# Row pair 0's two halves read x's chunks side by side, and x's mean is subtracted on ScalarE

### What does this kernel compute?

```python
# x, h: (8192, 128); adj: (8192, 8192); W: (128, 128)
def L0(x, adj, h):
    return 0.9 * (adj @ x) + 0.1 * h

def L1(values, adj, W, b):
    fc = values @ W + b
    d = jnp.sum(adj, axis=1)
    dis = 1.0 / (jnp.sqrt(d) + 1e-8)
    return (adj * dis[:, None] * dis[None, :]) @ fc

x = layernorm(x + L0(x, adj, h))
out = layernorm(x + L1(x, adj, W, b))
```

### What does the change do?

In row pair 0 the steps now alternate between the halves, (half 0, chunk 0), (half 1, chunk 0), (half 0, chunk 1) and so on, so that a new chunk of x is wanted every second step. Row pair 1 is ordered by hand: half 0's chunks 1 to 7, three of half 1's, half 0's known block, the rest of half 1's, and its known block. VectorE only sums x's rows and sets the column of ones; ScalarE scales the sums and subtracts the mean with one activation for each of the eight slices of a chunk. x's loads go on both queues, two quarters on each, and the loads of the weights and the bias come later in SyncE's queue. Visits that end close together have their epilogues at least 8 batches apart. In the epilogues that end before the first MID visit needs `normed`'s tile, the part to be stored is written to that tile and not to `h_in`'s, so that `h_in` is loaded again as soon as it has been read.

```diff
--- before.py
+++ after.py
@@ -39,8 +39,9 @@
 PART = 10
 BIAS = 11
 SPLIT_Y = 12
-STORE_PART = 12
+STORE_PART = 11
 LOAD_H = 14
+SPACING = 8
 
 
 MID_SUM = 2
@@ -75,7 +76,15 @@
 
 
     visits, steps = [], []
-    for i in range(chunks):
+
+
+    visits += [(FIRST, i, half) for i in range(2) for half in range(2)]
+    steps += [(half, c, False) for c in range(chunks) for half in range(2)]
+    light = list(range(1, chunks))
+    steps += [(2, c, False) for c in light] + [(3, c, False) for c in light[:3]] + [(2, 0, True)]
+    steps += [(3, c, False) for c in light[3:]] + [(3, 0, True)]
+
+    for i in range(2, chunks):
         for half in range(2):
             first = len(visits)
             visits.append((FIRST, i, half))
@@ -133,15 +142,22 @@
     first_end = end_batch[ended[FIRST][-1]]
     END = TOTAL + LAST_STORE + 1
 
+
+    begin_last = dict(enumerate(end_batch))
+    for u, v in zip(ended[FIRST], ended[FIRST][1:]):
+        begin_last[v] = max(end_batch[v], begin_last[u] + SPACING)
+
     def due(kind, n, stage):
 
-        return [rank[v] for v in ended[kind] if end_batch[v] + stage == n]
+        return [rank[v] for v in ended[kind] if begin_last[v] + stage == n]
 
 
 
     firsts_before = [sum(end_batch[u] <= first_batch[v] for u in ended[FIRST]) for v in ended[MID]]
     mid_behind_first = {m: before - 1 for m, before in enumerate(firsts_before)
                         if m == 0 or before > firsts_before[m - 1]}
+
+    FIRST_IN_H = min(behind for behind in mid_behind_first.values())
 
     def place(v):
         return 2 * visits[v][1] + visits[v][2]
@@ -158,7 +174,14 @@
                 free.append((last_bank[v], (LAST, rank[v])))
 
     def bank(v):
-        return rank[v] % 2 if visits[v][0] == FIRST else MID_BANK if visits[v][0] == MID else last_bank[v]
+        if visits[v][0] == FIRST:
+            return MID_BANK if rank[v] == 2 else rank[v] % 2
+        return MID_BANK if visits[v][0] == MID else last_bank[v]
+
+    def new_x(n):
+
+        c = n // (2 * PER_CHUNK) + 1
+        return c if n % (2 * PER_CHUNK) == 1 and c < CHUNKS else None
 
     def by_vector(n):
         return n % 2 == 0
@@ -211,6 +234,7 @@
         normed1 = nc.alloc_sbuf_tensor_at("normed1", [P, TILES, F], F32, offset=tiles_at + (PARTS + 1) * ROWS * 4)
         y_full = sb("y_full", [P, YC * FULLS, F])
         x_sum = sb("x_sum", [P, 2, SLICES])
+        x_shift = sb("x_shift", [P, 2, SLICES])
         acc_sb = sb("acc_sb", [P, TILES, P])
         resid = sb("resid", [P, TILES, F])
         h_in = sb("h_in", [P, TILES, F])
@@ -236,8 +260,12 @@
         side = psum("side", [P, ROWS])
 
 
-        part = h_in[:, :, :].rearrange("p t f -> p (t f)")
+
         mid_part = normed[:, :, :].rearrange("p t f -> p (t f)")
+
+        def part_of(e):
+            return mid_part if e < FIRST_IN_H else h_in[:, :, :].rearrange("p t f -> p (t f)")
+
 
         last_acc = [acc_sb, acc_sb1]
         last_nat = [nat[:, :, :], side[:, :].rearrange("p (t f) -> p t f", f=F)]
@@ -264,7 +292,8 @@
         eps_ready = sem("eps_ready")
         x_summed = sem("x_summed")
         x_shifted = sem("x_shifted")
-        x_centred = sem("x_centred")
+        x_shift_ready = sem("x_shift_ready")
+        x_ones = sem("x_ones")
         x_full_ready = sem("x_full_ready")
         x_high = sem("x_high")
         x_low = sem("x_low")
@@ -336,35 +365,29 @@
         def _(sp):
             load_x(sp, (0, 1), 0)
             load_adj(sp, (0, 1), 0)
+            load_x(sp, (0, 1), 1)
+            load_adj(sp, (0, 1), 1)
+            load_adj(sp, (0, 1), 2)
             sp.dma_start(w_sb[:, :], w).then_inc(const_loaded, 16)
             sp.dma_start(b_sb[:, :], b.rearrange("(a n) -> a n", a=1).to_broadcast((P, F))).then_inc(const_loaded, 16)
-            load_x(sp, range(QUADS), 1)
-            load_adj(sp, (0, 1), 1)
-            load_x(sp, range(QUADS), 2)
-            load_adj(sp, (0, 1), 2)
-            load_x(sp, range(QUADS), 3)
             for n in range(TOTAL):
                 if n % PER_CHUNK == PER_CHUNK - 1:
                     q = n // PER_CHUNK + RING
                     if q < LOADS:
                         sp.wait_ge(turned_ready, n + 1)
                         load_adj(sp, (0, 1), q)
-                    if q + 1 < CHUNKS:
-                        load_x(sp, range(QUADS), q + 1)
+                if new_x(n) and new_x(n) + 1 < CHUNKS:
+                    load_x(sp, (0, 1), new_x(n) + 1)
             for t in range(2):
                 sp.wait_ge(out_stored[t], LOAD * (BLOCKS // 2))
 
         @block.vector
         def _(dve):
-            def centre(c):
+            def sum_x(c):
                 dve.wait_ge(x_loaded[c], LOAD)
                 nc.vector.tensor_reduce(x_sum[:, c % 2, :], x_raw[:, c, :, :], AX_X, ALU.add).then_inc(x_summed, 1)
                 dve.wait_ge(x_summed, c + 1)
-                nc.vector.scalar_tensor_tensor(x_raw[:, c, :, :],
-                                               x_sum[:, c % 2, :].unsqueeze(2).to_broadcast((P, SLICES, F)), -1.0 / F,
-                                               x_raw[:, c, :, :], ALU.mult, ALU.add).then_inc(x_shifted, 1)
-                dve.wait_ge(x_shifted, c + 1)
-                nc.vector.memset(x_raw[:, c, :, F - 1], 1.0).then_inc(x_centred, 1)
+                nc.vector.memset(x_raw[:, c, :, F - 1], 1.0).then_inc(x_ones, 1)
 
             def low_of_psum(n):
                 t = n % SLOTS
@@ -426,9 +449,10 @@
                 dve.wait_ge(x1T_copied, e + 1)
                 dve.wait_ge(pre_ready, e + 1)
                 turned_x1 = acc_sb[:, :, :].rearrange("f s (a r) -> f a s r", a=QUADS)
-                into = part.rearrange("f (a s r) -> f a s r", a=QUADS, s=TILES)
+                into = part_of(e).rearrange("f (a s r) -> f a s r", a=QUADS, s=TILES)
                 if first_known[ended[FIRST][e]] is None:
-                    nc.vector.tensor_copy(into, turned_x1).then_inc(part_summed, 1)
+                    nc.vector.tensor_copy(into, side[:, :].rearrange("f (s a r) -> f a s r", a=QUADS,
+                                                                     s=TILES)).then_inc(part_summed, 1)
                 else:
                     dve.wait_ge(multiplied, end_batch[ended[FIRST][e]])
                     nc.vector.tensor_tensor(into, acc[2 + e % 2][:, :].rearrange("f (a s r) -> f a s r", a=QUADS, s=TILES),
@@ -497,12 +521,11 @@
                     last_scales(f)
 
             nc.vector.memset(eps_sb[:, :], LN_EPS).then_inc(eps_ready, 1)
-            centre(0)
-            centre(1)
+            sum_x(0)
             for n in range(TOTAL):
                 turn(n)
-                if n % PER_CHUNK == PER_CHUNK - 1 and 2 + n // PER_CHUNK < CHUNKS:
-                    centre(2 + n // PER_CHUNK)
+                if new_x(n):
+                    sum_x(new_x(n))
                 beside(n)
             for n in range(TOTAL, END):
                 beside(n)
@@ -510,7 +533,16 @@
         @block.scalar
         def _(act):
             def prepare(c):
-                act.wait_ge(x_centred, c + 1)
+                act.wait_ge(x_summed, c + 1)
+                nc.scalar.activation(x_shift[:, c % 2, :], x_sum[:, c % 2, :], ACT.Copy,
+                                     scale=-1.0 / F).then_inc(x_shift_ready, 1)
+                act.wait_ge(x_shift_ready, c + 1)
+                for s in range(SLICES):
+                    last = nc.scalar.activation(x_raw[:, c, s, 0:F - 1], x_raw[:, c, s, 0:F - 1], ACT.Identity,
+                                                bias=x_shift[:, c % 2, s:s + 1])
+                last.then_inc(x_shifted, 1)
+                act.wait_ge(x_shifted, c + 1)
+                act.wait_ge(x_ones, c + 1)
                 view = x_raw[:, c, :, :].rearrange("p (k s) f -> p k s f", s=BATCH)
                 full, split = x_of(c)
                 nc.scalar.copy(full, view[:, :, 0, :]).then_inc(x_full_ready, 1)
@@ -538,7 +570,7 @@
                     act.wait_ge(fc_done, e)
                     act.wait_ge(part_summed, e)
                 nc.scalar.activation(acc_sb[:, :, :].rearrange("f s (a r) -> f s a r", a=QUADS),
-                                     acc[e % 2][:, :].rearrange("f (a s r) -> f s a r", a=QUADS, s=TILES),
+                                     acc[bank(ended[FIRST][e])][:, :].rearrange("f (a s r) -> f s a r", a=QUADS, s=TILES),
                                      ACT.Copy, scale=by_row[:, 0:1]).then_inc(acc_copied, 1)
 
             def last_column(e):
@@ -562,6 +594,8 @@
                 mids = sum(end_batch[v] <= end_batch[ended[FIRST][e]] for v in ended[MID])
                 if mids > 0:
                     act.wait_ge(mid_stored, 16 * mids)
+                elif e > 0:
+                    act.wait_ge(part_stored, 16 * e)
                 for t in range(TILES):
                     last = nc.scalar.activation(normed[:, t, :], nat[:, t, :], ACT.Identity,
```

(37 more changed lines are left out.)

### Where does the old version spend its time?

The page is one execution under the profiler, slowest core; times in us unless marked ns, Lnnn a source line. Parts: engine busy times, 40 slices in busy tenths (PEclk is TensorE's granted clock), DMA queues, the critical chain, the costliest instruction groups (busy, mean ns, idle before and its releaser), DMA issues.

```text
span 1685.7 us, 17286 instructions
## 1 busy us (share of the span) xinstructions
PE 1591.4 (94%) x5984; PEld 1109.1 (66%) x5984; DVE 1228.4 (73%) x1361; ACT 741.0 (44%) x1098; POOL 1315.8 (78%) x664
## 2 busy tenths in 40 slices
PE   2688999999999999999999999999999999998895
PEld 1455667776777777777777777777767777665563
DVE  4978888878676666656585767767766767988885
ACT  2345555444444443434353444434334434555554
POOL 3788999888777677666687878777877777898886
PEclk9799999999999999999999999999999999998987
DMA  9999999999999999999999999999999999999991
GB/s 239 226 274 317 301 316 326 300 283 291 266 260 263 248 247 245 224 235 227 223 275 268 291 259 314 270 288 243 284 259 248 279 276 265 323 338 278 287 280 45
DMA packets 441462, 450.09 MB, mean 267 GB/s; under 512 B 17184, under 2 KB 435232, under 8 KB 441376
## 3 DMA queue, kind: packets, MB, share of 16 engines
q1 hardware_dynamic: 219648, 213.81, 51.5%
q10 hardware_dynamic: 211744, 210.00, 49.4%
q0 software_dynamic: 9984, 25.18, 5.2%
HBM read 438.44 MB, written 10.49 MB: 266 GB/s over the span
## 4 chain that ended last, share of the span: by engine, by line
PE 81%; DVE 8%; DMA 6%; issue 2%; POOL 1%; SPq 1%; ACT 1%; ACTq 0%; POOLq 0%; DVEq 0%
PE acc L829 37%; PE acc L820 23%; PE acc L841 18%; DMA adj_in<-in_adj_dram 5%; DVE turned L384 4%; DVE x_raw L363 1%; POOL low L672 1%; PE acc L804 1%; SPq L331 1%; PE nat L874 1%; DMA x_raw<-in_x_dram 1%; DVE turned_ps L389 1%; DVE bn L409 0%; PE side L868 0%; ACT high L529 0%
## 5 line engine op out<-in xcount | busy, mean ns | idle before, releaser
L672 POOL TENSOR_TENSOR low<-turned,high 128x1024 fp32r<-128x1024 f32 (+1 forms) x400 | 1171.8, 2947 | 315.1 <-ACT high L529 313.6
L384 DVE STREAM_TRANSPOSE turned<-adj_in 128x1536 f32<-128x1536 f32 (+1 forms) x400 | 814.1, 2035 | 348.6 <-PE acc L841 300.7
L529 ACT CAST high<-turned 128x1024 fp32r<-128x1024 f32 (+1 forms) x400 | 505.8, 1264 | 810.1 <-PE acc L829 490.1
L829 PE MATMUL acc<-high,x_split 128*128 128x512 f32 x1728 | 606.9, 466 | 3.9 <-ACT high L529 3.8
L829 PEld LDWEIGHTS acc<-high,x_split 128*128 128x128 f32 x1728 | 332.7, 194 | 209.4 <-issue 113.5
L829 PE MATMUL acc<-high,y_split 128*128 128x512 f32 x1344 | 429.2, 427 | 0.0
L820 PE MATMUL acc<-turned,x_full 128*128 128x512 f32 x576 | 304.7, 611 | 67.1 <-DVE turned L384 66.9
L829 PEld LDWEIGHTS acc<-high,y_split 128*128 128x128 f32 x1344 | 252.7, 188 | 103.3 <-issue 48.8
L841 PE MATMUL acc<-low,x_split 128*128 128x512 f32 x864 | 282.8, 394 | 3.7 <-POOL low L672 3.7
L820 PE MATMUL acc<-turned,y_full 128*128 128x512 f32 x448 | 229.5, 594 | 0.0
L841 PE MATMUL acc<-low,y_split 128*128 128x512 f32 x672 | 226.6, 391 | 0.1
(11 more groups left out here) (66 smaller groups left out, 510.0 us busy)
## 6 DMA issues: line engine op xcount, KB each, us to landing
adj_in<-in_adj_dram SPq DMA_DIRECT2D x400, 512.0 KB, 9.0
adj_in<-in_adj_dram ACTq DMA_DIRECT2D x400, 512.0 KB, 11.4
resid<-in_x_dram POOLq DMA_DIRECT2D x64, 64.0 KB, 6.9
h_in<-in_L_gnn_h_dram POOLq DMA_DIRECT2D x64, 64.0 KB, 6.7
part_scratch<-h_in POOLq DMA_DIRECT2D x16, 256.0 KB, 6.9
part_in<-part_scratch POOLq DMA_DIRECT2D x16, 256.0 KB, 6.9
out_dram<-normed POOLq DMA_DIRECT2D x64, 64.0 KB, 5.9
x_raw<-in_x_dram SPq DMA_DIRECT2D x30, 128.0 KB, 11.5
```

The lines of the kernel that those rows point to most:

```text
L384: nc.vector.transpose(turned[t][:, 0:m, :].rearrange("p s (g r) -> p s g r", r=QUAD), view[:, k * BATCH:k * BATCH + m, :, :]).then_inc(tur ...
L529: nc.scalar.copy(high[:, n % HIGHS, parts, :], turned[t][:, 1:1 + parts.stop, :]).then_inc(high_ready, 1)
L672: nc.gpsimd.tensor_tensor(low[t][:, 1:1 + parts.stop, :], turned[t][:, 1:1 + parts.stop, :], high[:, n % HIGHS, parts, :].bitcast(F32), AL ...
L829: last = nc.tensor.matmul(to, split[:, k * SPLITS + s, u, :], high[:, n % HIGHS, s, :], start=False, stop=False)
```

### How long did it take before?

| | before |
|---|---|
| median of 3 runs | 1689.64 us |
| the profiled execution's own time | 1687.45 us |
| its span | 1685.7 us |
| granted clock, mean | 0.978 |
| TensorE matmuls busy | 1591.4 us (94%) |
| VectorE busy | 1228.4 us (73%) |
| ScalarE busy | 741.0 us (44%) |
| GpSimd busy | 1315.8 us (78%) |
| moved by DMA | 450.09 MB, 267 GB/s |
| VectorE's share of the chain of waits | 8% |

### What was predicted before the run?

VectorE's queue bound the first 160 us; transfers were to bound it next, at about 132 us. Of these 28 us 8 were taken off: 1689.6 - 20 = 1670 us, between 1660 and 1682.

### Did it help?

Faster: a run takes 1.5% less time than it did.

The changed kernel takes 1667.47 us (median of 4 runs, 1660.35 to 1671.56), the kernel before 1690.97 us (median of 4, 1688.75 to 1693.49): a ratio of 0.9847, 95% interval 0.9825 to 0.987, or 23.5 us between the medians (which by themselves divide to 0.9861, inside the interval). The profiled executions differ by less, 1687.45 and 1669.25 us, with spans of 1685.7 and 1667.4 us.

The account below looks back on a forecast made before the run.

Parts of the forecast that it names:

- Where the time is won: First 160 us: TensorE is starved; from 240 us it never idles, so what is won before then shows in the end.
- The sum: Whole kernel: 1689.6 - 20 = 1670 us, expected between 1660 and 1682 us; faster 0.88.
- The new bound: Row pair 0: transfers of 37.7 MB at 308 GB/s take 122 us, with the start about 132 us instead of 160.
- the change takes the 28.8 us off VectorE: VectorE's queue ahead of the transposes: eight subtractions of the mean, 28.8 us, go to ScalarE, which has room.
- The 22.3 us wait for x: VectorE's queue waits 22.3 us for x, which comes on one queue only; the change spreads it over two.
- The 8 us taken off: Deduction from the 28 us gain: x's short packets, ScalarE's hold, late weights and bias, and transfer-bound steps afterwards.
- x's short packets: x's loads: one of the costs within the 8 us deduction, given no size of its own.
- ScalarE's hold: ScalarE's subtraction: each chunk holds up the next cast by an estimated 4 us; part of the 8 us deduction.
- The steps afterwards: After the early stretch: transfer-bound steps of 6.7 us against 6.2 us, part of the 8 us deduction.
- The way to the other side: Slower case: waits for y, two epilogues clogging queues, broken cast chain; 35 us lost against 20 gained, 1705 us; chance 0.06.

Follow-up runs that it names:

- the old order with both helpers: The kernel before, in its old order, with ScalarE subtracting the mean and x's loads on both queues: 1679.98 us, ratio 0.9923.

### Why was the prediction right in its sum and wrong on the subtraction?

The main cause of the 23.5 us is the alternating order together with x on two queues: with these two, and VectorE still subtracting the mean, the kernel took 1669.1 us, ratio 0.9854, where the whole change has 0.9847. By the start of row pair 1's first block VectorE is 26.3 us ahead. Of these, 11.2 us are won before its first block, which no longer stands behind chunk 1 of x (it starts at 13.03 us where it was 24.19), and 15.1 us over the 16 steps of row pair 0, in which a chunk of x is wanted only every second step. The order alone (with the weights early) took 1680.74 us, and nearly all of its lead was the earlier start; two queues alone, in the old order, took 1686.71 us. The order makes x needed at half the rate, and the two queues let it arrive at that rate.

- **Where the time is won: right.** The prediction said that TensorE starves in the first 160 us and never idles after 240 us, so that what is won early shows in the end. The changed kernel leads by 72 matmul records at 240 us, 18.8 us at 3.82 records a microsecond, and its profiled execution is 18.2 us shorter.
- **The sum: right.** It forecast 1670 us and the median is 1667.47 us. Row pair 0's 16 steps, 352 records, were to end at about 132 us before any deduction; at 140 us the changed kernel has 354 records, where the one before had 275.
- **The new bound: the pace was right, the bound is not settled.** Transfers were to set the pace at 308 GB/s; a chunk takes 14.6 us for 4.7 MB, 323 GB/s. But between 21 and 129 us VectorE never waits for adj. It waits for x, in a loop of about 10 us of landing and 4.3 us of preparation, after which ScalarE issues its half of the next load. GpSimd was put at 6.9 us a step; with VectorE subtracting it measured 14.6 us for two steps, 7.3 a step, when it didn't wait, and so is a limit of equal size, which the prediction listed and didn't weigh. Which of the three would have to give way first was not tested.
- **The step that failed: "the change takes the 28.8 us off VectorE".** The prediction named the subtraction first and largest among the causes. Undone alone in the changed kernel, it moved nothing that can be told from noise (1669.1 against 1667.47 us): with a chunk wanted every second step VectorE had room for it. In the old order it did count, though for less than 28.8 us: ScalarE's subtraction put alone into the kernel before won 9 us, and a step with x went from 12.4 to 11.0 us. In its steps with x VectorE then waited 16 us, where it had waited 4, for x out of SyncE's queue, which carried all of x. With x on two queues besides, the step was 9.7 us and the kernel took 1679.98 us, and there GpSimd was busy 39.9 of 40 us.
- **The 22.3 us wait for x: taken for a cost of the steps.** 18.2 of the 22.3 us lie before the first block (3.8 us for chunk 0 and 14.4 for chunk 1), and only 4.1 us in the steps with x. The change removes the 14.4 us by its order, since only chunk 0 is summed ahead of the first block.
- **The 8 us taken off: right in size, not in make-up.** They were to cover x's short packets, ScalarE's hold, the late weights, and slower steps afterwards. For the late weights alone 8.7 us were measured: with them early the kernel took 1658.75 us, ratio 0.98 (0.9782 to 0.9818), though only 5.9 us of it are seen by the end of row pair 0. The first matmul waited for the bias until 28.5 us, ScalarE had no free `high` buffer and VectorE stopped for ten, and the transfers ran at 256 GB/s between 28 and 44 us where they ran at 324 with early weights. That the whole deduction came to 8 us is luck as far as the runs show: x's short packets and ScalarE's hold have no run of their own.
- **The steps afterwards: misread.** They were to take 6.7 us where they took 6.2. The 6.2 us came from 283 records between 160 and 240 us, which hold a step with twice the matmuls; by VectorE's transposes the 16 steps of row pair 1 took 6.9 us each before. In the changed kernel they took 7.3 us, so 6 of the 26 us were given back; but with VectorE subtracting again they took 6.9 us, and with the weights early 7.0 us, so the loss isn't a steady one, and what makes it is open.
- **The way to the other side: did not come about.** Two epilogues in a row were to clog the queues. TensorE waited 3.7 us once, between 110 and 240 us, for the low part of y, and the kernel was not slower.
- **The clock is not the cause.** The granted clock in the first 100 us was 0.86 before and 0.98 after, and 141 records took TensorE 52.38 us where 229 took 66.12 us. But it was idle for the other 47.6 us before, and from 40 to 82 us the chain of waits was VectorE's alone.

### What carries over to other kernels?

Before crediting a relief of one engine, work out what each queue and engine has to do in the same step, since a second limit of nearly the same size may stand right behind the first: the subtraction's 28.8 us of VectorE were worth 9 us alone. Look also at when a wait falls: most of the 22.3 us wait for x stood before the first block, and what removed it was to ask for one chunk there in place of two. Spreading a one-time job over twice as many steps lowers the demand on every engine and queue in a step, where moving it from one engine to another lowers one and raises another. A small load that gates the first matmul belongs ahead of the bulk in its queue: some 6 to 9 us of 1667 hung on its place.

### What did the runs show of the hardware?

- VectorE's subtraction with two inputs in SBUF took 1.22 us beside an idle GpSimd, 4.2 to 4.5 us where it met the whole of one of GpSimd's two-input `low`s, and 8.31 us once, while GpSimd ran two of them, while the sum over the same 128 x 1024 tile stayed at 1.20 to 1.22 us.
- The transfers' busy share says little about how much they move: it stood at 1.14 with 224 to 230 GB/s before and at 1.11 to 1.13 with 318 to 338 GB/s after. In the old order with ScalarE subtracting, 30 to 90 us, SyncE's queue moved 9.11 MB and ScalarE's 5.26 MB, at 249 GB/s in all; in the changed kernel, 30 to 115 us, 13.12 and 12.80 MB at 312 GB/s. With ScalarE subtracting in the old order, issuing one of SyncE's loads took 0.4 us at the start and up to 4.8 us between 30 and 90 us. Whether it is the uneven load, the 512-byte rows of x or blocks not asked for in time that holds the rate down was not taken apart.
- The new order alone spread over 20 us in ten runs (1674.12 to 1693.99), where the old order with both helpers spread over 3 (1678.86 to 1681.89). What makes it so uneven is open.
